# Depthwise 7x7 as square PE tiles, a reordered grapher and an unrolled mix_norm

## The edit

Level 1 and level 2 of cpe go to a new function, `cpe_tiles`. The channels are split over the partitions beside the rows: at level 1 two groups of 32 channels times 64 rows, at level 2 four groups of 16 channels times 32 rows. Each group has its own square tile of PE (64 x 64 or 32 x 32, on the diagonal), and one matmul takes the four images as columns. All rows, bands and results have their own place in SBUF, in four batches. In grapher, fc2 moves from the last to the second place of PE's step. mix_norm is written out batch by batch; ACT, PE and DVE work on batches that lie further apart, buffers are deeper, the squares of the four tiles go to four column tiles of one bank, and rep reads row tiles of 32. The host arrays `band2` and `select` follow. In the diff, the last three loops over s are those of PE, ACT and DVE in mix_norm.

```diff
+def cpe_tiles(nc, name, src, bands, dst, size):
+    R = W = size
+    NG = P // R
+    KS = C // NG
+    BATCH = 4
+    KB = KS // BATCH
+    RING = 8 // NG
+    NW = IMG * W
...
+        rows = lambda g: slice(g * R, (g + 1) * R)
+        of_step = lambda k, g: acc[k % RING][g][rows(g), 0:NW].rearrange("h (m w) -> h m w", w=W)
+        per_batch = 16 * NG * (IMG + 1)
...
+            for t in range(BATCH):
+                for g in range(NG):
+                    at = slice(g * KS + t * KB, g * KS + (t + 1) * KB)
+                    sp.dma_start(band[rows(g), t * KB:(t + 1) * KB], bands[:, at, :, :]).then_inc(loaded[t], 16)
+                    for m in range(IMG):
+                        sp.dma_start(x[rows(g), t * KB:(t + 1) * KB, m, :], s_v[3:R + 3, at, m, :]).then_inc(loaded[t], 16)
+            for t in range(BATCH):
+                sp.wait_ge(added, (t + 1) * KB * NG)
+                for g in range(NG):
...
+                    for m in range(IMG):
+                        sp.dma_start(d_v[:, at, m, :], out[rows(g), t * KB:(t + 1) * KB, m, :]).then_inc(stored, 16)
...
+            for k in range(KS):
+                if k % KB == 0:
+                    pe.wait_ge(loaded[k // KB], per_batch)
+                reach(pe, added, (k - RING + 1) * NG)
+                for dw in range(7):
+                    for g in range(NG):
+                        mm = nc.tensor.matmul(of_step(k, g), band[rows(g), k, dw, :], x[rows(g), k, :, dw:dw + W],
+                                              start=(dw == 0), stop=(dw == 6))
+                mm.then_inc(summed, 1)
...
+                for g in range(NG):
+                    dve.tensor_tensor(out[rows(g), k], of_step(k, g), x[rows(g), k, :, 3:W + 3], ALU.add).then_inc(added, 1)
...
                 if there(s - 2):
                     ffn1(s - 2)
+                if there(s - 1):
+                    fc2(s - 1)
                 if there(s):
                     gc(s)
                 if there(s - 3):
                     ffn2(s - 3)
-                if there(s - 1):
-                    fc2(s - 1)
...
+    XR, YR, RR = 3, 4, 3
...
-        var = [ps(f"var{e}") for e in range(2)]
-        rep = [ps(f"rep{k}") for k in range(2)]
+        var = ps("var")
+        rep = [ps(f"rep{k}") for k in range(RR)]
...
+            for s in range(NB + 5):
+                if there(s):
+                    load(s)
+                if there(s - 5):
+                    store(s - 5)
...
+            def spread_out(b):
+                reach(pe, dev_made, b)
                 for k in range(TB):
-                    pe.wait_ge(squared, START + h * TB + (k + 1))
-                    last = mm(var[e][:], gather[:, k, :], sq[k][:], start=(k == 0), stop=(k == TB - 1))
+                    pe.wait_ge(squared, b * TB + k + 1)
+                    mm(var[quarter(k), :], sel[:, 0:32], sq[b % 2][k][:], start=True, stop=True).then_inc(var_summed, 1)
...
+            def back(b):
+                pe.wait_ge(inverted, b + 1)
                 for k in range(TB):
-                    reach(pe, normed, h * TB + (k - 1))
-                    mm(rep[k % 2][:], spread[:, k, :], inv[e][:], start=True, stop=True).then_inc(spread_made, 1)
+                    at = b * TB + k
+                    reach(pe, normed, at - RR + 1)
+                    mm(rep[at % RR][:], sel[quarter(k), 32:32 + P], inv[b % 2][quarter(k), :], start=True, stop=True)\
+                        .then_inc(spread_made, 1)
+
+            for s in range(NB + 2):
+                if there(s - 1):
+                    spread_out(s - 1)
+                if there(s):
+                    front(s)
+                if there(s - 2):
+                    back(s - 2)
...
+            for s in range(NB + 3):
+                if there(s):
+                    front(s)
+                if there(s - 3):
+                    back(s - 3)
+                if there(s):
+                    deviation(s)
...
+            for s in range(NB + 2):
+                if there(s - 1):
+                    invert(s - 1)
+                if there(s - 2):
+                    normalize(s - 2)
...
-            if l < 2:
+            if l < 1:
                 cpe_bands(nc, f"cpe{l}_", hx[l], a.band[l], cpe[l], SIZE[l])
+            elif l < 3:
+                cpe_tiles(nc, f"cpe{l}_", hx[l], a.band[l], cpe[l], SIZE[l])
```

More of the change, by code:

```diff
@@ L1858, in back @@
[L1858 to L1864 removed]
+                    reach(pe, squared, (b - 1) * TB + k + 1)
+                    mm(acc[k][:], w[:], x[b % XR][p][:, j * BANK:(j + 1) * BANK], start=True, stop=True).then_inc(summed, 1)
@@ L1866, in _, with front @@
+            for s in range(NB + 2):
[5 more added lines that the diff above has]
+                    back(s - 2)
         @block.scalar
         def _(act):
-            act.wait_ge(w_step, START + 8)
-            def front(h, e, i):
+            act.wait_ge(w_step, 8)
+            def front(b):
                 for k in range(TB):
[L1872 to L1879, removed]
@@ L1881, in back @@
-            def back(h, e, i):
-                for k, (p, j) in enumerate(tiles):
[L1883 to L1888, removed]
+                    act.wait_ge(summed, b * TB + k + 1)
+                    reach(act, normed, (b - YR) * TB + k + 1)
@@ new lines, in front, with deviation @@
+                    act.activation(y[b % YR][k][:], acc[k][:], ACT.Identity, bias=bc[:, 0:1]).then_inc(shifted, 1)
+                    reach(act, var_summed, (b - 2) * TB + k + 1)
+                    act.activation(sq[b % 2][k][:], acc[k][:], ACT.Square, bias=bc[:, 0:1]).then_inc(squared, 1)
+            def deviation(b):
+                act.wait_ge(var_summed, (b + 1) * TB)
+                reach(act, inverted, b - 1)
+                act.activation(dev[b % 2][:], var[:], ACT.Sqrt, bias=eps[:, 0:1]).then_inc(dev_made, 1)
@@ new lines, in back @@
+            def back(b):
+                reach(act, stored[b % 2], 32 * (b // 2))
+                for k, (p, j) in enumerate(tiles):
+                    act.wait_ge(normed, b * TB + k + 1)
+                    act.activation(out[b % 2][p][:, j, :], z[b % 2][k][:], ACT.Relu, bias=raw("lb"), scale=raw("lw")).then_inc(relued, 1)
+            for s in range(NB + 3):
[5 more added lines that the diff above has]
+                    deviation(s)
@@ L2074 @@
     arrays["conv2_w"] = conv_pairs(M("conv2_w"))
-    for l in range(2):
+    for l in range(3):
         arrays[f"band{l}"] = bands(L("blk_cpe_w")[l], SIZE[l])
-    for l in range(2, LEVELS):
+    for l in range(3, LEVELS):
         arrays[f"cpe_w{l}"] = both(L("blk_cpe_w")[l].reshape(C, 49))
@@ L2157 @@
     a.dec_w = [aps[f"dec_w{i}"] for i in range(4)]
-    a.band = [aps[f"band{l}"] for l in range(2)]
-    a.cpe_w = [None, None] + [aps[f"cpe_w{l}"] for l in range(2, LEVELS)]
+    a.band = [aps[f"band{l}"] for l in range(3)]
+    a.cpe_w = [None] * 3 + [aps[f"cpe_w{l}"] for l in range(3, LEVELS)]
     a.cpe_b, a.fc1_w, a.tab, a.raw = aps["cpe_b"], aps["fc1_w"], aps["tab"], aps["raw"]
```

134 lines of the change are left out of this document (64 added, 70 removed).

## What the kernel has to compute

```python
# encoder block, per level l
h = x + conv7x7_depthwise(x, cpe_w[l], cpe_b[l])      # "cpe"
h = bn(pw(h, fc1_w[l]))
xj = max over row and column shifts of masked (roll(h) - h)
h = gelu(bn(pw(concat(h, xj), gc_w[l])))              # from here: "grapher"
x = x + ls1 * bn(pw(h, fc2_w[l]))
f = gelu(bn(pw(x, ffn_w1[l])))                        # 64 -> 256 channels
x = x + ls2 * bn(pw(f, ffn_w2[l]))                    # then bn, relu, 2x2 max pool

# at the end of each wavelet round, over the 64 channels of a pixel: "mix_norm"
y = einsum('bchw,oc->bohw', u, conv_w) + conv_b
out = relu((y - mean(y)) / sqrt(var(y) + 1e-5) * ln_w + ln_b)
```

## Where the time went without the edit

| | before |
|---|---|
| median of 3 runs | 9370.02 us |
| the profiled execution | 9378.68 us, its span 9376.8 us |
| PE busy | 6280.3 us (67%) |
| DVE busy | 5327.1 us (57%) |
| ACT busy | 4362.6 us (47%) |
| POOL busy | 3216.9 us (34%) |
| DMA | 1,477,062 packets, 842 MB, mean 90 GB/s |

### Profiler output for the unedited kernel

How to read it: one execution, slowest core, us unless ns; L and a number is a source line. 1 busy time by engine, 2 the same in 40 slices (tenths; PEclk the granted TensorE clock), 3 DMA queues, 4 the chain that set the end, 5 groups by cost and what they waited for, 6 DMA issues and landing times. The chain is left out here.

```text
span 9376.8 us, 84057 instructions
## 1 busy us (share of the span) xinstructions
PE 6280.3 (67%) x26092; PEld 3162.9 (34%) x26286; DVE 5327.1 (57%) x5868; ACT 4362.6 (47%) x4790; POOL 3216.9 (34%) x1140
## 2 busy tenths in 40 slices
PE   7895666566666566676566623153998858988787
PEld 5671111111111111224211101142886546764453
DVE  2111888888888788442488666333222233575583
ACT  1223887788888788551488612101001211134445
POOL 0361888788888788000478302000000000000000
PEclk9997898889899888998888867566999978998898
DMA  7558111101210100456300212154657788943343
GB/s 124 140 188 226 19 19 27 54 27 18 36 18 19 63 27 10 134 152 114 94 1 10 65 55 44 32 96 129 103 90 134 164 168 149 233 120 126 117 119 130
DMA packets 1477062, 842.45 MB, mean 90 GB/s; under 512 B 638787, under 2 KB 1406041, under 8 KB 1462953
## 3 DMA queue, kind: packets, MB, share of 16 engines
q1 hardware_dynamic: 1261320, 718.06, 34.0%
q10 hardware_dynamic: 215456, 120.95, 5.5%
HBM read 534.22 MB, written 304.65 MB: 89 GB/s over the span
## 5 line engine op out<-in xcount | busy, mean ns | idle before, releaser
L1016 POOL TENSOR_TENSOR ag_D<-ag_X 128x2048 f32<-128x2048 f32 (+15 forms) x940 | 2909.9, 3111 | 1679.7 <-DMA ag_X<-h 1058.5
L1077 PE MATMUL ag_slot<-ag_S,ag_w 128*128 128x512 bf16 x4768 | 1422.4, 419 | 874.3 <-ACT ag_slot L1046 837.5
L1121 DVE TENSOR_TENSOR ag_J<-ag_J,ag_slot 128x1024 f32<-128x1024 f32 x1240 | 1514.2, 1221 | 279.7 <-PE ag_slot L1077 119.5
L1046 ACT ACTIVATE ag_slot<-ag_D 128x1024 f32<-128x1024 f32 x1280 | 1308.5, 1022 | 674.8 <-DVE ag_J L1128 619.7
L1128 DVE SCALAR_TENSOR_TENSOR ag_J<-ag_slot,ag_J 128x1024 f32<-128x1024 f32 (+14 forms) x1640 | 1539.2, 939 | 144.9 <-DVE ag_J L1121 6.4
L1030 ACT ACTIVATE ag_A<-ag_D 128x2048 f32<-128x2048 f32 x640 | 1212.2, 1894 | 0.1
L1077 PEld LDWEIGHTS ag_slot<-ag_S,ag_w 128*128 128x128 bf16 x4960 | 397.5, 103 | 2264.0 <-ACT ag_slot L1046 1881.9
L1070 PE MATMUL ag_dist<-ag_A,ag_given 128*32 128x512 f32 x5120 | 842.3, 736 | 455.9 <-ACT ag_A L1030 455.6
L255 PE MATMUL dc_ps<-dc_high,dc_w_high 128*128 128x512 f32 (+1 forms) x1056 | 424.6, 402 | 282.7 <-DVE dc_low L68 282.7
L1038 ACT ACTIVATE ag_S<-ag_dist,ag_limit 128x512 bf16<-128x512 f32 x640 | 486.3, 760 | 1.4 <-PE ag_dist L1070 1.4
L269 ACT ACTIVATE dc_out<-dc_ps,shift,scale 128x512 f32<-128x512 f32 (+1 forms) x88 | 67.3, 765 | 817.9 <-PE dc_ps L255 817.9
(11 more groups left out here) (208 smaller groups left out, 9845.4 us busy)
## 6 DMA issues: line engine op xcount, KB each, us to landing
ag_X<-h SPq DMA_DIRECT2D x18, 2048.0 KB, 13.0
xj<-ag_J SPq DMA_DIRECT2D x18, 2048.0 KB, 7.3
c_mul<-gated SPq DMA_DIRECT2D x64, 512.0 KB, 11.6
wa_x<-r SPq DMA_DIRECT2D x128, 256.0 KB, 2.9
u<-wa_x SPq DMA_DIRECT2D x128, 256.0 KB, 2.4
mn_x<-u SPq DMA_DIRECT2D x64, 512.0 KB, 5.3
cpe_band<-in_band SPq DMA_DIRECT2D x16, 1792.0 KB, 8.2
gr_hj<-h SPq DMA_DIRECT2D x168, 128.0 KB, 2.8
```

The source lines that it names most:

```text
L1016: pool.tensor_tensor(self.tile_part(self.d[u % self.DEPTH][:], u, piece), self.span(g, axis, there, there + hi - lo), self.span(g, axis, l ...
L1046: act.activation(self.slot[v % self.SLOTS][:].rearrange("c b s -> c (b s)"), self.d[u % self.DEPTH][:, h * self.SUB:(h + 1) * self.SUB], A ...
L1077: mm = self.nc.tensor.matmul(self.slot[v % self.SLOTS][:, b, :], self.w[:, weights + 2 * h + b, :], self.s[u % 3][:], start=False, stop=Tr ...
L1121: dve.tensor_tensor(best, best, new, ALU.max).then_inc(self.dve_steps, 1)
```

## Measured

New time over old: 0.9474, so faster.

The changed kernel takes 8871.17 us (median of 4 runs, 8870.74 to 8883.58), the kernel before 9367.6 beside it: ratio 0.9474, 95% interval 0.9457 to 0.9490.

What follows compares the result with a forecast made beforehand. Some forty-five stages behind barriers add up, each with its own bound. Gains of 122 + 75 + 35 + 222 = 454 us from 9378.7 gave 8925, 8916 on the median's scale, stated as 8920; range 8840 to 9060.

Steps and rivals of the forecast that it cites:

- four mechanisms: Gains in four places: grapher reorder 122 us, level 1 tiles 75, level 2 tiles 35, mix_norm's opened chain 222.
- Grapher, 122 forecast: Grapher: moving fc removes PE's 1.63 us wait for DVE's x1 per block, in some 75 of 88 blocks: 122 us.
- Level 1, 75 forecast: Depthwise level 1: paired square tiles, 13 start + 105 PE + 4 low clock + 10 last store = 132 us against 209.
- Level 2, 35 forecast: Depthwise level 2: SP's issue bounds it, 49 + 42 us and 4 to land, 95 against 130, 35 us gained.
- mix_norm, 222 forecast: mix_norm, twice: ACT decides at 8.4 us per batch, each stage 156 us against 267, 222 us gained.
- rival A: mix_norm: granted clock stays lower, PE's loop becomes the bound at 10.3 us per batch, 49 us, total 8970; chance 0.15.
- The loop that I put at 7.7 us: mix_norm: the other loop over a batch (dev, reciprocal, z, fourth rep, var, acc) takes 7.7 us, under ACT's 8.4.
- B: Depthwise levels 1 and 2: square tiles do not overlap, PE work +113 and +54 us, total 9085; chance 0.08.
- C: Grapher: the stall only moves, to fc's gelu or to the loads, +122 us, total 9040; chance 0.07.
- E: All four places: tiles keep PE's granted clock at its lower level, slower by 284 us, total 9660; chance 0.03.
- D: Everything small goes well: ACT at 8.0, PE at 96, SP at 0.4, more grapher blocks, total 8870; chance 0.10.
- The rest: Smaller selection matrix, one load semaphore for both pairs, plain semaphores without a start value: priced at nothing.

## Afterwards

### Why the prediction was right, point by point

The four mechanisms were right, and each has a run above that bears it out. The sum was 54 us too small, from three terms.

*Grapher, 122 forecast, 152 measured.* The 5.7 us per block came out at 5.70, and gelu holds fc only 10.5 us in five places over all levels. The step that failed is "the few blocks at both ends of each level gain nothing, and the eight blocks of levels 2 to 4 are ends only". The wait of the earlier trace rows carries its count: 64 times in 64 blocks, ends included. The run with fc2 last has it 88 times in 88 blocks. 88 x 1.70 = 150 was written down as the upper bound; it was the value.

*Level 1, 75 forecast, 78 measured* (its terms, 132 against 208.6, make 77), by errors that cancel: the start took 19.6 us, not 13, as the first batch's ten issues took 10.1 and the first matmul came 9.5 behind them, where I had 6.6 and 5; PE took 100.5, not 105 and 4 of low clock, its steps 3.05 us for 28 passes in 14 pairs, 0.2175 a pair, next to half of a 512-column pass.

*Level 2, 35 forecast, 50.5 measured.* That SP bounds it was right, and PE beside it (33 us, not 45, and under the 36 that I took for its floor from the earlier trace rows); the issue price was the mis-sized term. I took 0.66 and 0.4 us; the x loads took 1.85 / 4 = 0.46, the bands 0.43, the stores 32.51 / 64 = 0.51. Loads 43.6, stores 32.5 and landing 2.6 make the 78.7. The plain price of the earlier trace rows, 0.36, was nearer than level 1's 0.66. The gain that I gave for 0.36, 55, does not follow from my own terms: 29 + 23 + 4 = 56 is the stage, and the gain would be 74 if SP stayed the bound.

*mix_norm, 222 forecast, 219 measured.* ACT decides: nine operations spaced 0.57 us and four at 0.70 are 7.96, the undisturbed beat to the digit. My 8.4 per batch is the measured mean of the second stage (8.44 over thirteen batches; 8.27 in the first), but it is made otherwise than I had it. Undisturbed batches take 7.95 to 8.0, and some take up to 9.9, as from 8784.63 to 8794.53. In the latter the clock falls to 0.50 and acc takes 5.83 us. The timeline of it, and then the windows view of four microseconds in it:

```profile
8781.83 1.94 PE L1889 MATMUL mn_var<-mn_sq,mn_sel 128*32 128x512 f32 x8
8783.69 5.83 PE L1883 MATMUL mn_acc<-mn_x,mn_w 128*128 128x512 f32 x8
```

```profile
8784.00:8788.00 4.00, 4.00 (x5) 1.54 (x5) 3.35 (x1) 2.35 (x4) 0.00 (x0) 0.50 0.82 286
```

So rival A is in the run, but in single batches. The loop that I put at 7.7 us shows at 7.58 in the run with one operation of ACT less, at the full clock; but that is PE's round, with all of acc (3.63 us) and without the reciprocal (3.5 us) that I had in it, so the nearness of the two sums is luck. ACT's own 8.4 was too dear by 0.4, and the batches at the low clock made up for it, which is luck too. With two banks the clock was 0.86 to 0.87 over the batches of both stages and the beat 9.4: there rival A holds for the whole stage.

The drain that the Trainium skill (TensorEngine Tiling (Array Packing), Key Properties) speaks of stayed small: one change of tile shape more per grapher block, in the run with fc2 third, came with 0.15 us, below the 0.31 that I had set as its dear end. In a batch of mix_norm (8329.42 to 8337.00) each change takes 0.14 to 0.19 us more, from start to start, than its passes at 0.43: 3.63 for the eight of acc, 1.05 for the two of the fourth rep, 1.00 for the eight of var, four at once.

*The rivals.* B fell: the tiles overlap, in pairs and in fours, as long as the order interleaves them; grouped by tile, they still did in four of ten pass times. C fell: no stall came in x1's place. E fell: grapher kept 0.98. D was nearest: PE 97 us from its steps, SP under 0.5, all blocks of grapher, ACT 8.0 in the undisturbed beat; its 8870 is the time measured. That it hits is luck in part: its terms by my own prices (13 blocks more 21 us, PE 9, SP's 128 issues 33, ACT 10) make 73 from 8920, not 50, and the mean beat was 8.3 to 8.4, not 8.0. *The rest* was priced at nothing and gave 9 us, spread over the other stages in pieces under 4 us; repeated executions differ by as much.

### What to carry to other kernels

A wait's count is part of the row: when the stall appears once per block, in every block, ramps and short levels gain as the steady state does. Order the queue so that neighbours go to different tiles; grouped by tile they lost most of the overlap here, and the clock with it. A long DMA issue may be a full queue and not a dear instruction: moving it elsewhere then only lets the transfers collide earlier, while a smaller first batch starts the engine sooner.

### What the runs showed of the hardware that was not expected

- The granted clock was 0.50 over 279 and 138 us in which PE worked without a gap, for six of every ten pass times on one square tile alone; with two or four tiles side by side the same work had 0.97 and 0.79.
- In that order the first pass of a tile started before the last three of the tile ahead of it in the program (4306.88 us; the last of them came at 4308.16).
- The issue time of the same level 1 band DMA was 0.48 to 5.15 us on SP behind x rows, 0.70 on ScalarE's queue on average; of half the size, mostly 0.61 on SP.
- Between matmuls of two tile shapes in grapher, one change of shape more per block (gc, fc, main instead of fc, gc, main) came with 0.15 us per block.
- Four 32*32 tiles of 128 columns ran 224 recorded passes in 7.83 to 8.88 us, 0.14 to 0.16 us for each set of four.
